# Rows copied by batch, weight stores from another queue, and a new order of work around each step's end, in a long-convolution attention with a feed-forward network

### Which function is being tuned?

```python
kv = jnp.einsum('bhil,bhjl->bijhl', k_, v_)               # k = v = ctx
y = jnp.fft.irfft(jnp.fft.rfft(kv, n=fft_size) * kernel_f, n=fft_size)[..., :L]
out = jnp.einsum('bijhl,bhil->bjhl', y + kv * D[None, None, None, :, None], q_)
...
x = x + _L0_xattn_ref(ctx_2048, ctx_2048, _layernorm(x, axis=-1), L0_xattn_ssm_kernel, L0_xattn_D, 8)
...
gate, up = jnp.split(jnp.einsum('bsh,oh->bso', h_shard, w_gate_up), 2, axis=-1)
out = jnp.einsum('bsi,hi->bsh', jax.nn.silu(gate) * up, w_down)
...
x = x + _L0_ffn_ref(_layernorm(x, axis=-1), L0_ffn_w_gate_up, L0_ffn_w_down)
```

### What does the change do?

Each row transfer between DRAM and 128 partitions becomes four, one for each batch of 32 rows. ScalarE's queue, no longer SyncE's, issues the stores of prepared weights. GpSimd, no longer VectorE, makes the remainder a_lo of the feed-forward activations, and its pair products wait for VectorE's products of the head two before. In the slots ahead of the first unit the step's end comes after the head's products, and the transposes into hT come two slots later; after that they come at the head of the next slot. Head 8's products are held until slot 9. The transposes of context, query and weights have other places, and the output is stored by step and not by tile.

```diff
-        def rows(dram, n, bb):
-            return dram[bb * BLOCK_BATCHES:(bb + 1) * BLOCK_BATCHES, n * STEP_ROWS:(n + 1) * STEP_ROWS, :]
+        def batch_rows(dram, n, bb, b):
+            return dram[bb * BLOCK_BATCHES + b, n * STEP_ROWS:(n + 1) * STEP_ROWS, :]
+        def batch_of(block, b):
+            return block[b * STEP_ROWS:(b + 1) * STEP_ROWS, :]
...
+        def hidden_of(s):
+            n = post_of(s - 2) if s - 2 < LAG - 1 else None
+            return n if n is not None else post_of(s - 1) if s - 1 >= LAG - 1 else None
+        def multiplied_in(s):
+            return head_of(s) if s != LAG - 1 else None
+        def held_in(s):
+            return head_of(s - 1) if s == LAG else None
         def prepared(s, place):
-            if s in (STEP_HEADS - 1, 2 * STEP_HEADS - 1):
-                return [(0, 2 * (s // STEP_HEADS) + e) for e in range(2)] if place == 1 else []
+            if s in (LAG - 4, LAG - 2):
+                return [(0, (s - LAG + 4) + e) for e in range(2)] if place == 2 else []
...
+            def store_step(n):
+                for bb in range(BB):
+                    sp.wait_ge(added, blocks_to[end[n]] + PASSES[end[n]][1].index(n) * BB + bb + 1)
+                    for b in range(BLOCK_BATCHES):
+                        sp.dma_start(batch_rows(out, n, bb, b), batch_of(acc_of(n, bb), b)).then_inc(stored, 16)
...
             def pair_products(g):                                  # GpSimd
                 wait(pool, y_ready, (g - 1) * LB)
+                wait(pool, multiplied, 3 * (g - 1))
...
+            def split_a(p, c):                                     # GpSimd
+                pool.wait_ge(a_hi, CHUNKS * p + c + 1)
+                hi, lo = (part[:, c * TILE:c * TILE + columns(p)] for part in a_part[p % 2])
+                nc.gpsimd.tensor_tensor(lo, a_full[:, c, 0:columns(p)], hi.bitcast(F32),
+                                        ALU.subtract).then_inc(a_split, 1)
...
+            def keep_gate_up(g):                                   # ScalarE
+                act.wait_ge(w_split, w_at[g, 2 * CHUNKS - 1] + 1)
+                for part in range(2):
+                    act.dma_start(gu_dram[g, part].bitcast(F32),
+                                 w_gu[g % 2][part][:, :].bitcast(F32)).then_inc(gu_kept[g % 2], 16)
...
             for s in range(SLOTS + 1):                             # VectorE
-                if post_of(s - 1) is not None:
-                    split_h(post_of(s - 1))
+                if hidden_of(s) is not None:
+                    split_h(hidden_of(s))
+                if held_in(s) is not None:
+                    products(held_in(s))
+                    reduce(held_in(s))
...
+                if p is not None:
+                    multiply(p, 0)
+                add_down(last, 0)
+                behind = s < LAG - 1
+                if post_of(s) is not None and not behind:
                     add_attention(post_of(s))
...
+                if multiplied_in(s) is not None:
+                    products(g)
+                if post_of(s) is not None and behind:
+                    add_attention(post_of(s))
...
             for s in range(SLOTS + 1):                             # TensorE
+                late = last is None
+                if hidden_of(s) is not None and not late:
+                    transpose_h(hidden_of(s))
                 if g is not None:
-                    for j in range(LB - 1):
+                    for j in range(LB if late else LB - 1):
                         convolve(g, j)
-                if u is not None:
-                    gate_up(u, 0, 0)
-                if last is not None:
-                    down(last, 0)
+                if context_of(s) is not None and late:
+                    transpose_c(context_of(s))
+                if hidden_of(s) is not None and late:
+                    transpose_h(hidden_of(s))
+                if p is not None:
+                    gate_up(p, 0, 0)
                 for e in prepared(s, 0):
                     transpose_w(*e)
+                if p is not None:
+                    gate_up(p, 0, 1)
+                down(last, 0)
...
```

More of the change, by code:

```diff
@@ L44, in xattn_ffn @@
     WNAT = 4
[L45 to L50, removed]
-    PARTS = ((0, 0), (0, 1), (1, 0))
+    ACC_STEPS = 6
+    ROW_INC = 16 * BLOCK_BATCHES
+    assert (LB, STEPS, BB, DIAG, GROUPS) == (4, 8, 2, 4, 8)
+    PARTS = ((0, 0), (0, 1), (1, 0))
+    PASSES = [(t * GROUPS + g, (TILE_STEPS * t, TILE_STEPS * t + 1))
+              for t in range(STEPS // TILE_STEPS) for g in range(GROUPS)]
+    LOADS = PASSES[-1][0] + 1
+    LAG = TILE_STEPS * STEP_HEADS + 1
+    SLOTS = len(PASSES) + LAG
+    first_of = {w: min(p for p, (v, _) in enumerate(PASSES) if v == w) for w in range(LOADS)}
+    last_of = {w: max(p for p, (v, _) in enumerate(PASSES) if v == w) for w in range(LOADS)}
+    begin = {n: min(p for p, (_, steps) in enumerate(PASSES) if n in steps) for n in range(STEPS)}
+    end = {n: max(p for p, (_, steps) in enumerate(PASSES) if n in steps) for n in range(STEPS)}
+    blocks_to = [BB * sum(len(steps) for _, steps in PASSES[:p]) for p in range(len(PASSES) + 1)]
     KROW = PAD + L + 1
@@ L220, in xattn_ffn @@
         for s in range(SLOTS):
+            late = pass_of(s - 1) is None
+            if context_of(s) is not None and late:
+                t_order += [("c", context_of(s), bb) for bb in range(BB)]
+            if hidden_of(s) is not None:
+                t_order += [("h", hidden_of(s), bb) for bb in range(BB)]
             t_order += [("w",) + gu for gu in prepared(s, 0)]
@@ L223, in xattn_ffn @@
                 t_order += [("o", post_of(s), bb) for bb in range(BB)]
+            t_order += [("w",) + gu for gu in prepared(s, 1)]
+            if context_of(s) is not None and not late:
+                t_order += [("c", context_of(s), bb) for bb in range(BB)]
             if query_of(s) is not None:
                 t_order += [("q", query_of(s), bb) for bb in range(BB)]
-            t_order += [("w",) + gu for gu in prepared(s, 1)]
-            if context_of(s) is not None:
-                t_order += [("c", context_of(s), bb) for bb in range(BB)]
             t_order += [("w",) + gu for gu in prepared(s, 2)]
-            if post_of(s) is not None:
-                t_order += [("h", post_of(s), bb) for bb in range(BB)]
         t_at = {key: i for i, key in enumerate(t_order)}
@@ L265, in load_rows @@
                         sp.wait_ge(t_ready, t_done("c", n - 1, bb))
[L266 to L269, removed]
+                    for b in range(BLOCK_BATCHES):
+                        sp.dma_start(batch_of(cnat[:, bb, :], b), batch_rows(ctx, n, bb, b)).then_inc(c_loaded[bb], 16)
+                if n >= ACC_STEPS:
+                    sp.wait_ge(stored, ROW_INC * BB * (n - ACC_STEPS + 1))
                 wait(sp, x_stats, n * BB)
                 for bb in range(BB):
-                    sp.dma_start(acc_of(n, bb), rows(x, n, bb)).then_inc(x_loaded[bb], 16)
+                    for b in range(BLOCK_BATCHES):
+                        sp.dma_start(batch_of(acc_of(n, bb), b), batch_rows(x, n, bb, b)).then_inc(x_loaded[bb], 16)
             def load_toep(g):
@@ L302, in load_gate_up @@
[L302 to L327, removed]
+            def load_gate_up(w):
+                if w < GROUPS or w >= LOADS:
+                    return
+                sp.wait_ge(gu_kept[w % 2], 32 * (GROUPS // 2))
+                sp.wait_ge(up_ready, CHUNKS * (last_of[w - 2] + 1))
+                for part in range(2):
+                    sp.dma_start(w_gu[w % 2][part][:, :].bitcast(F32),
+                                 gu_dram[w % GROUPS, part].bitcast(F32)).then_inc(gu_loaded[w % 2], 16)
@@ new lines, in load_down @@
+            def load_down(w):
+                if w < GROUPS or w >= LOADS:
+                    return
+                sp.wait_ge(d_kept[w % 2], 32 * (GROUPS // 2))
+                sp.wait_ge(d_ready, blocks_to[last_of[w - 2] + 1])
+                for part in range(2):
+                    sp.dma_start(w_d[w % 2][part][:, :].bitcast(F32),
+                                 d_dram[w % GROUPS, part].bitcast(F32)).then_inc(d_loaded[w % 2], 16)
+            def store_step(n):
+                for bb in range(BB):
+                    sp.wait_ge(added, blocks_to[end[n]] + PASSES[end[n]][1].index(n) * BB + bb + 1)
+                    for b in range(BLOCK_BATCHES):
+                        sp.dma_start(batch_rows(out, n, bb, b), batch_of(acc_of(n, bb), b)).then_inc(stored, 16)
@@ L329, in _ @@
             for bb in range(BB):
-                sp.dma_start(cnat[:, bb, :], rows(ctx, 0, bb)).then_inc(c_loaded[bb], 16)
+                for b in range(BLOCK_BATCHES):
+                    sp.dma_start(batch_of(cnat[:, bb, :], b), batch_rows(ctx, 0, bb, b)).then_inc(c_loaded[bb], 16)
             sp.wait_ge(kp_ready, 2)
@@ L343, in _ @@
                         load_natural(i)
[L344 to L349, removed]
```

(177 more changed lines are left out.)

121 lines of the change are left out of this document (61 added, 60 removed).

### Where does the old version spend its time?

One profiled execution on the slowest core, in us unless ns is written; L12 is line 12 of the kernel. 1 busy time (PEld: TensorE's weight loads), 2 busy tenths in 40 slices (PEclk: granted clock), 3 DMA queues, 4 the chain that ended last, 5 costly groups with the idle time before them and its releaser, 6 DMA issues.

```text
span 803.8 us, 8907 instructions
## 1 busy us (share of the span) xinstructions
PE 748.7 (93%) x3392; PEld 604.7 (75%) x3392; DVE 440.9 (55%) x578; ACT 229.0 (28%) x642; POOL 107.8 (13%) x90
## 2 busy tenths in 40 slices
PE   3869789999999999999999999999999999999994
PEld 2657577877878878887788787887788878888883
DVE  2788864477555675546665576546554543333332
ACT  2545343432333422332223312332222111111110
POOL 3334211011101112110121112110010000000000
PEclk9998899999999999999999999999999999999998
DMA  3320535566356646546443445543443345445511
GB/s 115 115 102 30 208 130 186 209 220 233 137 216 231 218 168 227 210 165 206 178 160 127 140 150 191 203 170 157 170 171 150 131 190 183 183 180 228 220 53 52
DMA packets 42617, 134.94 MB, mean 168 GB/s; under 512 B 3600, under 2 KB 11792, under 8 KB 34384
## 3 DMA queue, kind: packets, MB, share of 16 engines
q1 hardware_dynamic: 42216, 133.79, 45.4%
q10 hardware_dynamic: 360, 0.59, 0.2%
HBM read 104.92 MB, written 29.44 MB: 167 GB/s over the span
## 4 chain that ended last, share of the span: by engine, by line
PE 75%; DVE 13%; ACT 4%; issue 3%; DMA 3%; POOL 0%; ACTq 0%; DVEq 0%
PE ps L729 38%; PE ps L747 18%; PE ps L711 15%; PE ps L675 5%; DVE oT L534 3%; DVE prod L512 2%; DMA toep<-kpad 2%; DVE xn L563 1%; DVE a_full L602 1%; DVE stats L580 1%; DVE prod L516 1%; DVE gu_lo L595 1%; DMA kpad<-prod 1%; ACT ysb L413 1%; DVE a_lo L569 1%
## 5 line engine op out<-in xcount | busy, mean ns | idle before, releaser
L729 PE MATMUL ps<-hT_hi,gu_hi 128*128 128x512 f32 x512 | 209.3, 409 | 2.8 <-DVE hT_lo L590 2.8
L729 PE MATMUL ps<-hT_hi,gu_lo 128*128 128x512 f32 x512 | 200.0, 391 | 0.0
L729 PE MATMUL ps<-hT_lo,gu_hi 128*128 128x512 f32 x512 | 199.6, 390 | 0.0
L609 DVE TENSOR_TENSOR acc<-ps,acc 128x512 f32<-128x512 f32 x128 | 88.1, 688 | 197.7 <-PE ps L747 197.5
L711 PE MATMUL ps<-kv,toep 128*128 128x288 f32 x640 | 176.8, 423 | 12.3 <-DMA toep<-kpad 6.9
L711 PEld LDWEIGHTS ps<-kv,toep 128*128 128x128 f32 x640 | 122.4, 197 | 53.7 <-ACT ysb L415 15.6
L382 POOL TENSOR_TENSOR kv<-cT 128x1024 f32<-128x1024 f32 x32 | 66.4, 2075 | 357.6 <-PE ps L711 244.8
L729 PEld LDWEIGHTS ps<-hT_hi,gu_hi 128*128 128x128 f32 x512 | 96.2, 188 | 23.6 <-DVE hT_lo L590 3.7
L729 PEld LDWEIGHTS ps<-hT_hi,gu_lo 128*128 128x128 f32 x512 | 96.1, 188 | 20.6
L729 PEld LDWEIGHTS ps<-hT_lo,gu_hi 128*128 128x128 f32 x512 | 96.3, 188 | 20.3
L463 ACT ACTIVATE a_hi<-a_full 128x512 fp32r<-128x512 f32 x64 | 40.5, 633 | 225.8 <-DVE a_full L602 225.8
(11 more groups left out here) (48 smaller groups left out, 510.3 us busy)
## 6 DMA issues: line engine op xcount, KB each, us to landing
gu_hi<-gu_parts SPq DMA_DIRECT2D x24, 1024.0 KB, 7.2
gu_lo<-gu_parts SPq DMA_DIRECT2D x24, 1024.0 KB, 9.5
d_hi<-d_parts SPq DMA_DIRECT2D x24, 512.0 KB, 3.5
d_lo<-d_parts SPq DMA_DIRECT2D x24, 512.0 KB, 4.5
toep<-kpad SPq DMA_DIRECT2D x32, 256.0 KB, 3.7
wnat<-in_L_ffn_w_gate_up SPq DMA_DIRECT2D x32, 256.0 KB, 3.9
gu_parts<-gu_hi SPq DMA_DIRECT2D x8, 1024.0 KB, 5.3
gu_parts<-gu_lo SPq DMA_DIRECT2D x8, 1024.0 KB, 7.4
```

The lines of the kernel that those rows point to most:

```text
L609: nc.vector.tensor_tensor(to, ps[:, D_BANK + i % 2, :], to, ALU.add).then_inc(added, 1)
L729: ins = nc.tensor.matmul(ps[:, UP_BANK if up else GATE_BANK, :], w_gu[u % 2][a][:, at:at + P], hT[b][:, (t % 2 * LB + j) * TILE:(t % 2 * L ...
```

### How fast was the old version?

| | before |
|---|---|
| median of 3 runs (range) | 809.02 us (806.1 to 809.9) |
| profiled execution, its span | 805.97 us, 803.8 us |
| TensorE busy | 748.7 us, 93% |
| VectorE busy | 440.9 us, 55% |
| ScalarE busy | 229.0 us, 28% |
| GpSimd busy | 107.8 us, 13% |
| chain that ended last | PE 75%, DVE 13%, ACT 4%, issue 3%, DMA 3% |
| data moved | 134.94 MB, mean 168 GB/s |

### What did the forecast say?

VectorE was taken to set the pace until the first gate matmul at 100.68 us; from about 200 us TensorE hardly waits. Gains 5 + 7 + 3 + 5 + 5 - 0.4, about 25 us, gave 784 us, range 770 to 800.

### Faster or slower?

Change in run time: -4.7%.

The changed kernel takes 771.0 us (median of 4 runs, 770.19 to 771.68) beside 809.46 us for the kernel before on the same chip. The ratio is 0.9531, with a 95% interval from 0.9501 to 0.9562: 38 us less. In the profiled executions the span goes from 803.8 to 769.4 us, 34.4 us less; the profiled execution before, of 805.97 us, was a quick one of its kernel, and the one after, of 771.68 us, the longest of its four, so the profiles lie some 4 us closer together than the medians.

A forecast was written before the change was run, and what follows sets the result against it.

The forecast's parts named there:

- Moving each block of 128 rows as four batches: Tail: storing by batches was to make the 10.1 us from last addition to the span's end 5 us shorter.
- the 10.1 us behind the last addition: Tail: from the last addition's end at 793.72 us to the span's at 803.8, read as one 256 KB store.
- Loads on more engines, and weight stores moved to ScalarE's queue: Ahead of the first gate matmul: about 3 us off waits such as 8.04 us for a Toeplitz block.
- the load of 8.04 us: Wait for a Toeplitz block, given as the example of waits that better loads would shorten by about 3 us.
- Holding head 8 back: Before the first gate matmul: head 8 waits for the last hidden block's split, about 5 us gained.
- the step's end behind the head: Before the first gate matmul: step 0's end after the head, transposes two slots later, estimated 7 us gained.
- GpSimd's wait for VectorE's products: Convolutions after the first unit: pair products wait for VectorE's products, a possible cost of about 1.5 us each.
- the strongest case to the other side: Convolutions after the first unit: 23 heads lose 35 us, time 819 us; chance of slower overall 0.06.
- GpSimd's 2075 ns: GpSimd's pair products take 2075 ns and more, and queue behind subtractions of about 1 us.
- The turned order and the subtractions off VectorE: Between 160 and 200 us and later steps: turned order and 64 subtractions of 804 ns off VectorE, 5 us gained.
- GpSimd's slower last subtraction: Tail: takes about 0.4 us back from the 5 us gained by batches.

### Why the forecast time came near, and which of its steps failed

The forecast was 784 us, 25 us less than before; 771.0 us were measured, 38 us less, just inside the low end of the range from 770 to 800 us. The direction, the stages and the size of the tail came out, but the largest part of the gain in the head phase, the stretch up to the first gate matmul, was put down to the wrong cause, and one part of the change was taken for a cost. With one part at a time turned back in the changed kernel, the time rose by 14.1 us for the row transfers, 9.8 for GpSimd's wait, 9.1 for the order from the second unit on, 3.3 for the order up to slot 9, 0.6 for the queue of the weight stores and 0.1 for the subtractions on GpSimd. The last two are within the spread of the runs. The measured gain thus has three main causes: row transfers on more DMA engines, GpSimd kept away from VectorE's products, and the order of work in the units. The six add up to 37 of the 38 us, but only by chance: up to the first gate matmul the row transfers, the wait and the order add up to some 22 us that TensorE lost beyond the usual distances of its matmuls, where 15.4 were gained, so the parts overlap there; in the units they all add up to some 9 of the 13.8 gained.

- Moving each block of 128 rows as four batches was to shorten the tail by 5 us: this held. With whole blocks the tail, from the last matmul to the end, ran at 0.26 of the DMA engines and 102 GB/s, in the changed kernel at 0.58 and 148 GB/s, and it lasted 11.0 and 5.9 us. The Trainium skill, DMA: Bandwidth & Descriptors, in the section on why a DMA increments its semaphore by 16, says that a copy uses as many engines, up to 16, as divide the slowest dimension of both its patterns; for a block whose pattern in DRAM begins with 4 batches that is 4 engines. The trace agrees: 0.26 of 16 is 4.2. One reading was wrong: the 10.1 us behind the last addition were taken for one store of 256 KB, but SyncE had issued four of them from 789.65 us on (start, length in all):

```profile
789.65 4.64 SPq L327 DMA_DIRECT2D out<-acc  x4
```

  At 102 GB/s, 10.1 us move about 1 MB, so nearly all of the four was still to move. After the change sixteen issues of 0.46 us each set the length of the tail.
- Loads on more engines, and weight stores moved to ScalarE's queue, were to take 3 us off the waits ahead of the first unit: right in kind for the loads, and too small. Whole blocks gave back 2.0 us ahead of the first matmul and 6.9 between it and the first gate matmul. Toeplitz blocks behind such transfers took 9.87 and 9.14 us to land, in the changed kernel 4.7 us at most. TensorE waited for three of them; the first wait, of 3.44 us, is as long in the changed kernel, the other two, of 2.95 and 2.53 us, are gone. The second block of context rows cost it 3.55 us and costs 1.15. The stores gave nothing: with them back in SyncE's queue the kernel took 771.59 us, and in the kernel before the first of them is issued at 92.7 us, long after the load of 8.04 us. The estimate of 3 us had taken one 8.04 us load for its size and had not asked how many loads stand behind row transfers.
- Holding head 8 back was to give 5 us, the step's end behind the head 7 us: this step failed. With the order up to slot 9 turned back the kernel took 774.3 us, so with the other parts in place it is worth 3.3 us and not 12; what it is worth without GpSimd's wait was not tried. VectorE did set the pace there, as the forecast said, but it was slow for another reason, the next one: for the same 85 instructions ahead of the first gate matmul it was busy 72.35 us before and 64.54 us with the old order and the wait.
- GpSimd's wait for VectorE's products stood in the forecast only as a cost, 35 us in the strongest case to the other side, and not in the sum: this step failed, and with the sign reversed. Without the wait the kernel took 780.79 us, 9.8 us more. The forecast priced the wait by GpSimd's 2075 ns and never asked why that and VectorE's products varied in length. Ahead of the first gate matmul a product that met a pair product took 2.23 us and not 1.23, and four normalisations of hidden rows took 5.4 us and not 2.0. For the same instructions VectorE was busy 69.0 us, with the wait 60.1 us; TensorE's granted clock was 0.90 and 0.98 on the mean, and its busy time 74.0 and 68.1 us. The Trainium skill, SBUF — State Buffer, section Who interferes with whom, says that a VectorE instruction with two SBUF inputs contends with a GpSimd instruction that reads SBUF, that the ports they share are an exclusive lock, and that the order of issue decides which of the two blocks. The trace agrees: a product begun at 26.90 us, while a pair product ran until 28.04, ended at 29.13, 1.09 us after it, and alone such a product takes 1.23.
- The turned order and the subtractions off VectorE were to give 5 us in the units: the order gave more, the subtractions nothing. With the old order from the second unit on the kernel took 780.11 us, 9.1 us more; in units 0 to 7 TensorE lost 9.7 us beyond the usual distances of its matmuls, where the changed kernel loses 2.4. With the subtractions back on VectorE it took 771.1 us. In the old order transposes of weights and of other rows stood back to back, and the third block waited for the first one's rounding (0.61 us) and subtraction (0.70); such waits were 7.0 us, and 1.4 in the changed kernel, which is 5.6 of the 9.1 us. Under the old order the subtractions may still have mattered: with that order restored, but a_lo on GpSimd, units 0 to 7 lost 9.7 us, while the kernel before lost 14.1. Which part took the rest was not tried.
- GpSimd's slower last subtraction was to take 0.4 us of the tail back: it took about 0.6, as TensorE waits 1.4 us for it and 0.8 where VectorE makes it (1284 and 683 ns).

So the sum came near by luck: the order up to slot 9, counted at 12 us where it gives 3.3, and GpSimd's wait, left out where it gives 9.8, nearly cancel. The gain was 38.5 us and the forecast one 24.6; of the 14 us between them about 6 are row loads (9 us, not 3) and 4 the order of the units (9, not 5). As the parts overlap, these shares are rough, and some 4 to 5 us of the gain in the units came back with no single part; their cause stays open.

### What carries over to other kernels?

Where a window without other traffic shows a constant small share of the DMA engines, as 0.26 here, look at the first dimension of the transfer's pattern, and count every load that stands behind it in the queue. Before moving work off a busy engine, see whether the same instruction varies in length (1.23 and 2.23 us): keeping a neighbour away from it was worth 9.8 us, and giving the neighbour 64 of its subtractions nothing in the new order. Where transposes share two PSUM banks, put matmuls between the pairs: that took away waits of 5.6 us here.

### What was not expected of the hardware?

- A short VectorE instruction can pay several times its own length for a meeting with GpSimd: the third product of a head takes 0.42 us alone and took 2.12 beside a pair product that began 0.27 us before it. Not only products pay: a normalisation takes 0.54 us alone and took 2.1 beside a pair product, and in the changed kernel the sixteen normalisations of queries still take 1.16 us on the mean. VectorE's reductions take 2.28 us on the mean with GpSimd's wait and without it. The losses go both ways: GpSimd's small second pair product took 1.44 us behind the first, and 0.45 in the same place in the changed kernel.
- The meetings also cost TensorE its clock. The fence has, of the kernel without GpSimd's wait, TensorE's first transpose after its longest wait for VectorE ahead of the first gate matmul, and four windows of 2 us (length, busy us and instructions of PE, weight loads, DVE, ACT and POOL, granted clock, DMA share, GB/s).

```profile
66.46 1.94 PE L733 MATMUL ps<-ident,cnat 128*128 128x128 f32 x8 [4.28 <-DVE gu_lo L650]
...
62.00:64.00 2.00, 0.18 (x1) 0.00 (x0) 2.00 (x3) 0.69 (x3) 1.09 (x2) 1.00 0.28 82
64.00:66.00 2.00, 0.00 (x0) 0.00 (x0) 2.00 (x4) 0.00 (x0) 0.00 (x0) 0.64 0.17 53
66.00:68.00 2.00, 1.54 (x8) 1.57 (x8) 2.00 (x3) 0.35 (x1) 0.00 (x0) 0.50 0.00 0
...
72.00:74.00 2.00, 2.00 (x10) 1.42 (x9) 2.00 (x1) 0.96 (x5) 2.00 (x2) 1.00 0.00 0
```

  While TensorE waits 4.28 us for VectorE, its clock falls from full speed (2.4 GHz, 1.00 here) to half (1.2 GHz, 0.50), and the work after the wait runs at half speed for some us. Three such waits lie ahead of this kernel's first gate matmul, of 3.41, 4.28 and 2.73 us. Of the 10.9 us by which its first gate matmul comes later, 5.9 are longer matmuls.
